# Two steps moved in the static orders of GpSimd and VectorE, and the residual loaded one place sooner

## The edit

The bias addition (`res-1`) stands directly behind the fourth normalising of the batch before (`norm3-1`) and no longer behind `norm0 wdeq`. The first quantising part (`wqa`) stands behind `max0` of the same turn, where it was the last word of the turn before (`wqa+1`). The load of the residual for batch i is issued as soon as x2 of batch i-1 is there, behind the store of x2, instead of in the next turn behind a load of x.

```diff
-DVE_LINE = ("otlo2-1 max0 rope2 wqb recip0 wqc otlo3-1 ctlo1+1 peak-2 max1 rope3 bn0+3 recip1 bn1+3 otlo0 max2 "
-            "x2_0-1 ctlo0+2 recip2 rope0+1 xtlo0+2 x2_1-1 wlo otlo1 max3 rope1+1 recip3 xtlo1+2 wqa+1")
-POOL_LINE = "stat+2 stat2-2 norm3-1 norm0 wdeq res-1 norm1 norm2"
+DVE_LINE = ("otlo2-1 max0 wqa rope2 wqb recip0 wqc otlo3-1 ctlo1+1 peak-2 max1 rope3 bn0+3 recip1 bn1+3 otlo0 max2 "
+            "x2_0-1 ctlo0+2 recip2 rope0+1 xtlo0+2 x2_1-1 wlo otlo1 max3 rope1+1 recip3 xtlo1+2")
+POOL_LINE = "stat+2 stat2-2 norm3-1 res-1 norm0 wdeq norm1 norm2"
@@
             load_x(3)
+            load_res(0)
             for i in range(BATCH + 2):
                 if i >= 1 and i + 3 < BATCH:
                     load_x(i + 3)
-                if 1 <= i <= BATCH:
-                    load_res(i - 1)
                 if GATE_LAG <= i < IC + GATE_LAG:
                     load_w(i - GATE_LAG)
@@
                 if 1 <= i <= BATCH:
                     sp.wait_ge(x2_ready, TT * i)
                     sp.dma_start(x2_tiles[i - 1], x2[:, :, :]).then_inc(x2_stored, 16)
+                if 1 <= i < BATCH:
+                    load_res(i)
```

## The computation

```python
# x, ctx: (16, 256, 512) f32; 16 heads of 32
x = x + attention(layernorm(x), ctx, ctx)      # Wq, Wk, Wv, Wo with biases, rope, causal softmax
x = x + ffn(layernorm(x))                      # w_gate, w_up (1536, 512), w_down (512, 1536)

def attention(Q, K, V):
    q, k, v = Q @ Wq.T + bq, K @ Wk.T + bk, V @ Wv.T + bv      # split into heads
    q, k = rope(q), rope(k)
    probs = softmax(where(causal, q @ k.T / sqrt(32), -inf))
    return (probs @ v) @ Wo.T + bo

def ffn(x):   # the input and each result between are rounded to a 16-bit step of their own maximum
    up, gate = x @ dequant(w_up).T, x @ dequant(w_gate).T
    return (gate * sigmoid(gate) * up) @ dequant(w_down).T

def dequant(w):   # blocks of 32 inputs
    s = max(max(abs(w), block) / 7, 1e-12)
    return clip(round(w / s), -8, 7) * s
```

## Baseline

| what | before |
| --- | --- |
| median of 3 runs | 1478.11 us (1476.37 to 1478.48) |
| the profiled execution | 1474.87 us, span 1473.0 us |
| TensorE busy | 1359.1 us (92%) |
| VectorE busy | 1187.4 us (81%) |
| ScalarE busy | 965.5 us (66%) |
| GpSimd busy | 345.4 us (23%) |
| TensorE busy from 250 to 300 us | 48.25 of 50.00 us, granted clock 1.00 |
| VectorE busy from 250 to 300 us | 44.47 of 50.00 us |

### Profiler output for the unedited kernel

How to read it: one execution, slowest core, us unless ns; L and a number is a source line. 1 busy time by engine, 2 the same in 40 slices (tenths; PEclk the granted TensorE clock), 3 DMA queues, 4 the chain that set the end, 5 groups by cost and what they waited for, 6 DMA issues and landing times.

```text
span 1473.0 us, 26343 instructions
## 1 busy us (share of the span) xinstructions
PE 1359.1 (92%) x10084; PEld 779.4 (53%) x10084; DVE 1187.4 (81%) x1921; ACT 965.5 (66%) x2027; POOL 345.4 (23%) x328
## 2 busy tenths in 40 slices
PE   6899999999999999989999999999999409999999
PEld 5666676666676667654444444444444104444444
DVE  7978899988998989856888887889899898655441
ACT  7988888888988888765422223999889893222210
POOL 1555445555444554430110111000000000000000
PEclk9999999999999999999999999999999759999999
DMA  7011122111121111133433333677689999667632
GB/s 252 30 59 59 66 73 73 65 59 73 73 73 59 59 44 44 37 122 125 176 115 122 122 136 130 229 256 247 242 310 314 396 395 371 217 234 236 228 100 86
DMA packets 101565, 224.87 MB, mean 153 GB/s; under 512 B 8768, under 2 KB 21184, under 8 KB 99776
## 3 DMA queue, kind: packets, MB, share of 16 engines
q1 hardware_dynamic: 100864, 219.00, 42.1%
q10 hardware_dynamic: 576, 4.19, 0.8%
HBM read 140.32 MB, written 82.84 MB: 151 GB/s over the span
## 4 chain that ended last, share of the span: by engine, by line
PE 49%; issue 4%; DVE 2%; ACT 1%; POOLq 0%; POOL 0%
PE ffn_banks L1297 32%; PE ffn_banks L1319 17%; DVE ffn_wide L1514 0%; ACT ffn_ring L1359 0%; DVE ffn_peaks L1521 0%; DVE ffn_wide L1513 0%; ACT ffn_ring L1355 0%; DVE qg L1644 0%; DVE ffn_rises L1519 0%; ACT ffn_wide L1376 0%; DVE ffn_wide L1675 0%; DVE ffn_wide L1703 0%; DVE ffn_rest L1642 0%; DVE ffn_peaks L1529 0%; DVE ffn_peaks L1526 0%
## 5 line engine op out<-in xcount | busy, mean ns | idle before, releaser
L1297 PE MATMUL ffn_banks<-ffn_wide,ffn_rest 128*128 128x512 f16 x2304 | 498.3, 379 | 2.3 <-DVE ffn_wide L1514 2.3
L1297 PEld LDWEIGHTS ffn_banks<-ffn_wide,ffn_rest 128*128 128x128 f16 x2304 | 225.4, 98 | 275.0 <-DVE ffn_wide L1514 2.5
L1319 PE MATMUL ffn_banks<-ffn_rest,ffn_wide 128*128 128x512 f16 x1152 | 248.8, 379 | 1.1 <-DVE ffn_wide L1679 1.1
L645 ACT ACTIVATE qg<-score_banks,neg_max 128x128 f32<-128x128 f32 (+1 forms) x512 | 209.1, 467 | 6.1 <-DVE neg_max L516 6.0
L1319 PEld LDWEIGHTS ffn_banks<-ffn_rest,ffn_wide 128*128 128x128 f16 x1152 | 112.7, 98 | 137.1 <-DVE ffn_wide L1679 1.4
L1474 ACT ACTIVATE ffn_u_steps<-ffn_ring,ffn_scales 128x1024 int16<-128x1024 f32 x48 | 55.0, 1148 | 151.6 <-DMA ffn_ring<-ups_dram 141.4
L420 POOL TENSOR_TENSOR qg<-qg,per_sum 128x512 f32<-128x512 f32 x64 | 85.9, 1341 | 256.5 <-DVE per_sum L520 256.5
L1376 ACT ACTIVATE ffn_rest<-ffn_banks,ffn_row_back 128x1024 f32<-128x1024 f32 x66 | 72.9, 1104 | 93.0 <-PE ffn_banks L1297 88.9
L422 POOL TENSOR_TENSOR qg<-qg,per_sum 128x1024 f32<-128x1024 f32 x64 | 133.7, 2089 | 0.0
L645 ACT ACTIVATION_READ_ACCUMULATOR qg<-score_banks,neg_max 128x1 f32 x512 | 130.0, 254 | 0.0
L654 ACT ACTIVATE pt<-ring_banks 128x512 f32<-128x512 f32 x128 | 71.1, 624 | 38.8 <-PE ring_banks L795 38.7
(11 more groups left out here) (204 smaller groups left out, 2678.2 us busy)
## 6 DMA issues: line engine op xcount, KB each, us to landing
ffn_ring<-ups_dram SPq DMA_DIRECT2D x44, 512.0 KB, 5.8
ups_dram<-ffn_rest SPq DMA_DIRECT2D x42, 512.0 KB, 3.8
ffn_wide<-ups_dram SPq DMA_DIRECT2D x13, 1024.0 KB, 14.0
gates_dram<-ffn_rest SPq DMA_DIRECT2D x24, 512.0 KB, 2.7
ffn_ring<-gates_dram SPq DMA_DIRECT2D x24, 512.0 KB, 4.7
signs_dram<-qg SPq DMA_DIRECT2D x24, 512.0 KB, 4.3
qg<-signs_dram SPq DMA_DIRECT2D x48, 256.0 KB, 7.1
ffn_rest<-w_parts_dram SPq DMA_DIRECT2D x36, 256.0 KB, 4.8
```

The lines of the kernel that those rows point to most:

```text
L645: last = act.activation(prob[:, s % 2, h, lo:hi], score_banks[:, h, lo:hi], ACT.Exp, bias=neg_max[:, s % 2, part, h:h + 1], accum_out=row_ ...
L1297: last = pe.matmul(banks[:, pair_of(s), half, :], w[:, m % 2, wp, c, :], xq[:, xp, n, c, :], start=(k == 0), stop=(k == 3 * DC - 1))
L1319: last = pe.matmul(down_banks[:, g % 2, t, :], oq[:, g % 2, op, m, t * P:(t + 1) * P], w_down[:, wp, wk, c], start=(start and k == 0), sto ...
```

## A guess before measuring

TensorE, some 95% busy in fixed order in the attention stage, was taken to bound the kernel through waits for normalised probabilities. 1478.1 - 9 + 6 = 1475, less a microsecond or so from small waits: 1474 us, range 1465 to 1481 us.

## On the chip

Change in run time: +0.69%.

The changed kernel took 1487.76 us (median of four runs, 1485.29 to 1488.17) against 1477.5 us for the kernel before in the same runs: a ratio of 1.0069, with a 95% interval of 1.0055 to 1.0084. It is slower by about 10 us. The forecast was 1474 us.

A forecast was written before the change was run, and what follows sets the result against it.

The forecast's parts named there:

- a gain of 9 us: Attention stage: bias addition no longer holds VectorE's rope instruction, so the 0.57 us wait ahead of the second transposing goes, 16 times.
- a loss of 6 us: 12 batches: with the first quantising part moved, TensorE's wait ahead of the first transposing grows, 6 us lost for 0.5 us.
- a microsecond from smaller waits: TensorE in the attention stage: VectorE's freed time should trim other small waits by a microsecond or so.
- how late the first reciprocal comes: VectorE, 12 batches: maxima can start only 0.9 us earlier, so the first reciprocal comes 0.5 to 1 us later.
- nearly all that TensorE loses: Attention stage: waits for normalised probabilities, 0.57 us ahead of the second transposing and 0.99 us ahead of the first.
- The other side: First reciprocal slips the whole 1.7 us in 12 batches, 20 us against 9, 1486 us; slower by over 0.2%: chance 0.20.

## Review

### Why the prediction was wrong

**Which way it went.** The forecast was 1474 us, faster by 4 us, as the sum of a gain of 9 us, a loss of 6 us and a microsecond from smaller waits. Measured was 1487.76 us against 1477.5 us, slower by 10.3 us. The main cause is the gate weights' first quantising part, moved from the end of a turn to the place between the first maxima and the first reciprocal on VectorE. With this move alone the kernel took 1490.94 us, 13.2 us more than before; with everything of the change but this move it took 1472.09 us, 5.7 us less. The way is short: the part delays the reciprocal, GpSimd's first normalising waits for that, and TensorE, with its instructions in fixed order, waits ahead of the first transposing. In ten turns with gate weights that wait grew from 7.6 to 18.3 us, and these turns took 395.8 us in place of 385.0 us. About 3 us of this difference are two falls of TensorE's clock in the profiled execution.

**The step that failed: how late the first reciprocal comes.** The prediction saw this path. It said that the part, once it no longer meets GpSimd's normalising, shrinks to 1.7 us, that the maxima in front start up to 0.9 us earlier, that the reciprocal comes 0.5 to 1 us later, and it then charged 0.5 us for 12 turns, 6 us. The part did shrink, to 1.6 us. But the maxima start only 0.45 us sooner on average, since their scores are not there before, and the stretch from maxima to reciprocal grew by 1.52 us: 1.52 - 0.45 = 1.07 us a turn. Over the 12 turns with gate weights the wait grew by 12.7 us. The lower end of a range had been put into the sum without a row that supported it. There was hardly any slack to take it up: in the ten turns with gate weights before, VectorE idled ahead of this reciprocal in five, for 0.16 to 0.34 us, and in the other five not at all, against 0.9 us in the two turns just before them, which have no gate weights.

**One turn was read where two kinds alternate.** The prediction took the rows for this step from turn 7. In turns 5, 7, 9, 11 and 13 of the kernel before, the first maxima start 1.96 us after TensorE begins their scores, so that they can come 0.8 us sooner, and the wait ahead of the first transposing is about 1.0 us. In turns 6, 8, 10 and 12 they start after 1.18 us already, and the wait is 0.51 us, as in this row of turn 6:

```profile
272.94 1.09 PE L795 MATMUL ring_banks<-ident,qg 128*128 128x128 f32 x8 [0.51 <-POOL qg L422]
```

In the changed kernel both kinds start the maxima 1.14 us after the scores and wait 1.81 us. So the wait grew by 0.8 us in the kind that was read and by 1.3 us in the other.

**The gain of the bias addition: right in kind, too large in size.** It was said that GpSimd's bias addition holds VectorE's rope instruction for 1.87 us (2.56 against 0.69 us) and that moved it no longer would. It no longer did: not one of the 64 rope instructions lasted over 1 us. But 9 us were expected, from one wait of 0.57 us times 16 batches. In ten turns before, all waits ahead of the second transposing came to 1.8 us, 0.18 us a turn; the one that was read was not typical. The whole gain, measured with the quantising part back in its place, is 5.7 us. It had also been said that nearly all that TensorE loses are waits for normalised probabilities; in the ten turns they are 9.4 of 16.8 us, and 4.6 us are waits for exponentials ahead of the third group's scores. That held work became free is not time off the end: VectorE was busy 30.0 us less in the changed kernel.

**Two terms were added that do not add.** With the quantising part moved and the bias addition left in its old place, the wait ahead of the second transposing was already gone in the ten turns, though the rope instruction was still held. So the freed rope instruction had nothing to gain there: the six of these turns that no fall of the clock touches in either kernel have the same lengths within 0.02 us, held or free. VectorE waited for the exponentials instead, 20.1 us against 7.1 us from 180 to 600 us. The three turns without gate weights gained 2.2 us (114.9 to 112.7 us). The part alone cost 13.2 us and the whole change 10.3 us; the 2.9 us between them fit this, but their two intervals overlap.

**The other side had been named.** The strongest way to a slower kernel was given as a full 1.7 us of slip in 12 batches, 20 us against the gain of 9 us, for 1486 us. These terms give 1478.1 + 20 - 9 = 1489 us; the sum was off by 3 us. The slip was smaller, 1.07 us, and so was the gain against it, so that the measured 1487.76 us lies near the named time by luck in the sizes: the path was the right one.

**What was ruled out.** That the late rope step costs the time, through the third group's scores: with the rope step ahead of the part and the reciprocal behind it the kernel took 1489.92 us and the same wait stood ahead of the first transposing, 18.1 us in the ten turns. That the reciprocal's place is all that matters: with the reciprocal ahead of all the quantising, the wait ahead of the first transposing was gone, but the kernel took 1493.38 us, since the second maxima came late instead and TensorE waited 13.2 us, not 4.6 us, ahead of the third group's scores.

**Why the old place was cheap.** VectorE has idle time at the end of the turn. The next turn opens with the low part of the third group's heads, which waits for ScalarE. Ahead of it VectorE idles 24.8 us from 180 to 600 us in the changed kernel, but only 1.8 us with the part put back, which fills this time. Here are these waits of the two, in this order:

```profile
DVE ot L532 <- ACT ot L662: 24.8, 13, 2.6
```

```profile
DVE ot L532 <- ACT ot L662: 1.8, 7, 0.3
```

**What stays open.** The sooner load was not tried apart from the bias addition; their 5.7 us are known only together. The falls of the clock are known from one profiled execution of each kernel, so the medians cannot be corrected for them.

### What to carry to other kernels

In a loop whose engines run fixed orders, read for each step whose result the bounding engine awaits whether its engine idled just before it. If not, everything put ahead of it is paid in full; idle time elsewhere in the turn is where work belongs. A wait is read over many turns before it is multiplied, and of a range in one's own sum the end that the rows support is used. On VectorE, work put behind the instruction that releases GpSimd can grow to a multiple of its length: here a clamp of 0.43 us took 2.07 us. Stretches of two kernels are compared turn by turn, since a fall of the clock in one of them is easily taken for an effect of the change.

### What the runs showed of the hardware

VectorE and GpSimd hold each other up, and which of VectorE's instructions are held is plain in these rows. Held while GpSimd works on SBUF: the product of 128x16 with its floor (1.40 against 0.17 us), the rope sum (2.56 against 0.69 us), the product into int16 (1.64 against 0.69 us), the clamp of int16 (2.07 against 0.43 us). Not held: maxima over PSUM, and the 128x256 subtraction with one operand in PSUM, 0.48 us beside a normalising. It works the other way too: with VectorE's multiplication under way, the normalising's first half took 1.37 us in place of 1.04 us. By the Trainium skill, "SBUF — State Buffer", section "Who interferes with whom", the two share a pair of ports as an exclusive lock, kept for a whole instruction, a VectorE instruction with two SBUF inputs contends with a GpSimd instruction that reads SBUF, and one in a two-port mode contends with GpSimd; all the instructions above fit that. The expectations counted on held instructions getting free, but not on others getting held in the reordered kernels. That cost 1.4 us in each turn with gate weights where the reciprocal stood ahead of all three parts, and 2.4 us where only the second and third part stood behind it.

The second is a short fall of TensorE's clock. The windows of 5 us in the changed kernel (busy time of PE, PEld, DVE, ACT, POOL, then granted clock, DMA share, GB/s):

```profile
190.00:195.00 5.00, 3.15 (x52) 2.51 (x50) 4.93 (x10) 3.33 (x7) 3.54 (x2) 1.00 0.50 149
195.00:200.00 5.00, 4.87 (x29) 4.18 (x30) 4.65 (x9) 3.72 (x14) 1.09 (x2) 0.66 0.33 117
```

The timeline of TensorE at this place:

```profile
195.13 1.45 PE L796 MATMUL ring_banks<-ident,qg 128*128 128x128 f32 x8 [1.98 <-POOL qg L423]
196.38 1.06 PE L801 MATMUL ring_banks<-ident,qg 128*128 128x128 f32 x4
197.23 0.63 PE L701 MATMUL ring_banks<-xt,attn_hi 128*128 128x256 f16 x2
```

After a wait of 1.98 us the transposings and the first projections ran for some 4 us at the lower of the two levels (1.2 GHz): a pair of projections takes 0.63 us here and 0.38 us elsewhere. The same was seen once more at 550 us, behind a wait of 1.81 us, with a granted clock of 0.79 from 548 to 556 us. The nine other waits of 1.81 us had no such fall behind them, and in the attention stage of the kernel before, from 20 to 632 us, the granted clock was 1.00 throughout. (A third fall of the changed kernel, from 632 to 636 us, stands behind other waits at the end of the stage.)

The price can be read from turns of equal work. With the quantising part moved alone the wait in turn 4 is as long, but no fall follows:

```profile
198.85 1.09 PE L795 MATMUL ring_banks<-ident,qg 128*128 128x128 f32 x8 [1.96 <-POOL qg L422]
```

This turn 4 takes 39.08 us, that of the changed kernel 40.58 us; turn 13 takes 38.32 us against 39.80 us. So a fall cost 1.5 us: 0.7 us for the transposings (195.13 to 197.23 is 2.10 us, where before from 272.94 to 274.31 it is 1.37 us), and the rest for the projections behind them.

The longer wait and the falls go together. Three kernels have waits of 1.8 to 2.0 us ahead of the first transposing in turns 4 to 14: the changed one, the one with the part moved alone, and the one with the rope step first. Of these 33 waits seven have a fall right behind them. The other four kernels, where this wait is never over 1.01 us, have no fall in these turns, though two of them wait up to 1.3 us ahead of the third group's scores. Between 60 and 92 us there were falls in three kernels, two behind a wait of 1.7 us for exponentials and one behind a wait of 1.05 us, while the changed kernel also waited 1.73 us for exponentials at 87 us and had none. Why one wait brings a fall and a like one does not stays open.
